# Turning a unit's attention output in one piece behind a value group, and its row maxima once per unit

### What does this kernel compute?

```
mod = (silu(c) @ wmod).reshape(2, 6, 1, 128)      # sa, ca, ga, sb, cb, gb; |ga|, |gb| >= 0.25
h   = layernorm(x) * (1 + ca) + sa
q, k, v = h @ w_q.T, h @ w_k.T, h @ w_v.T          # 16 heads of 8
weights = softmax(q @ k.T * 8 ** -0.5)             # per head, 1024 x 1024
x   = x + ga * (concat(weights @ v) @ w_o.T)
h   = layernorm(x) * (1 + cb) + sb
x   = x + gb * (experts(h) + bias)                 # 8 experts, 128 -> 512 -> 128, gelu, top 2
```

### What was edited?

The output of a unit, four 128 x 128 float32 transposes, was turned in two halves of two transposes, at the ends of the steps 1 and 5 of a unit (in the last pass, from its second unit on, of 0 and 1). Now all four stand together, directly behind the value group of step 1, into one bank, and one ScalarE copy follows. The maxima of the two head pairs were turned and copied separately, four steps apart; now one transpose of twice the rows and one copy serve both, at the place of the second. The ring then has 136 entries in a pass over four units instead of 144, which three doesn't divide; two entries that hold nothing (`SKIPS`, at steps 12 and 28) make it 138.

```diff
-        LAST_OUT = {(3 * KT, "out", 0): 4, (3 * KT + 1, "out", 1): 2}
-        def out_step(q, last, h):
-            return h if last and q >= KT else 1 + 4 * h
+        OUT_STEP = 1
+        LAST_OUT = {(3 * KT + OUT_STEP, "out", 0): 4}
+        SKIPS = (12, 28)
...
-            maxima = [(q, "max", pair) for pair, lead in ((0, LEAD_MA), (1, LEAD_MB))
-                      if (q + lead) % KT == 0 and (not last or q + lead < STEPS)]
-            return exps[:2] + maxima + exps[2:] + [(q, "out", h) for h in range(2) if q % KT == out_step(q, last, h)]
+            maxima = [(q, "max", 0)] if (q + LEAD_MB) % KT == 0 and (not last or q + LEAD_MB < STEPS) else []
+            outs = [(q, "out", 0)] if q % KT == OUT_STEP else []
+            skips = [(q, "skip", 0)] if q in SKIPS else []
+            return exps[:2] + maxima + outs + skips + exps[2:]
...
-                if start_of(i, q, LEAD_MA):
-                    u, t, _ = stream(i, q, LEAD_MA)
-                    send_max_rows(sp, u + 1, t, 0)
                 if start_of(i, q, LEAD_MB):
                     u, t, _ = stream(i, q, LEAD_MB)
+                    send_max_rows(sp, u + 1, t, 0)
                     send_max_rows(sp, u + 1, t, 1)
...
-                src = ps[:, ring_bank(i, q, "out", h), 0:CH // 2].rearrange("p (t j w) -> p t j w", t=CT // 2, j=QH)
-                ac.activation(o_raw[:, h * CT // 2:(h + 1) * CT // 2, :, :], src[:, :, :, 0:VC], ACT.Copy).then_inc(s["o_copied"], 1)
+                src = ps[:, ring_bank(i, q, "out", 0), :].rearrange("p (t j w) -> p t j w", t=CT, j=QH)
+                ac.activation(o_raw[:, :, :, :], src[:, :, :, 0:VC], ACT.Copy).then_inc(s["o_copied"], 1)
...
-                    if p == 1 and start_of(i, q, LEAD_MA):
-                        copy_max(i, q, 0, stream(i, q, LEAD_MA)[0] + 1)
                     if p == 1 and start_of(i, q, LEAD_MB):
-                        copy_max(i, q, 1, stream(i, q, LEAD_MB)[0] + 1)
+                        copy_max(i, q, stream(i, q, LEAD_MB)[0] + 1)
+                    if p == 1 and turned_out(i, q):
+                        copy_out(i, q, turned_out(i, q)[0] + 1)
...
-            def turn_out(i, q, u_next, h):
-                ring_free(pe, i, q, "out", h)
+            def turn_out(i, q, u_next):
+                ring_free(pe, i, q, "out", 0)
                 pe.wait_ge(s["acc_copied"], u_next)
-                for t in range(h * CT // 2, (h + 1) * CT // 2):
-                    mm = pe.transpose(ps[:, ring_bank(i, q, "out", h), t % 2 * P:(t % 2 + 1) * P], o_sb[:, t * P:(t + 1) * P], ident[:, :])
+                for t in range(CT):
+                    mm = pe.transpose(ps[:, ring_bank(i, q, "out", 0), t * P:(t + 1) * P], o_sb[:, t * P:(t + 1) * P], ident[:, :])
                 mm.then_inc(s["o_turned"], 1)
...
                     if value and p == 1:
                         value_tile(i, q)
-                    if p == 1 and start_of(i, q, LEAD_MA):
-                        turn_max(i, q, stream(i, q, LEAD_MA)[0] + 1, 0)
                     if p == 1 and start_of(i, q, LEAD_MB):
-                        turn_max(i, q, stream(i, q, LEAD_MB)[0] + 1, 1)
-                for h in range(2):
-                    if turned_out(i, q, h):
-                        turn_out(i, q, turned_out(i, q, h)[0] + 1, h)
+                        turn_max(i, q, stream(i, q, LEAD_MB)[0] + 1)
+                    if p == 1 and turned_out(i, q):
+                        turn_out(i, q, turned_out(i, q)[0] + 1)
```

More of the change, by code:

```diff
@@ L118, in adaln_block @@
         mparts = sb("mparts", [P, 2, 2, MROWS, CT], BF16)
-        mrow_sb = [sb(f"mrow_sb{n}", [2 * MROWS * CT, P], BF16) for n in range(2)]
+        mrow_sb = sb("mrow_sb", [4 * MROWS * CT, P], BF16)
         probs = sb("probs", [P, PRING, QH, CH])
@@ L202, in adaln_block, with turned_out @@
         TAIL_RING = (0, 1, 4, 5, 7)
-        LAST_OUT = {(3 * KT, "out", 0): 4, (3 * KT + 1, "out", 1): 2}
-        def out_step(q, last, h):
-            return h if last and q >= KT else 1 + 4 * h
-        def turned_out(i, q, h):
-            at = out_step(q, type(i) is int and i > 0, h)
-            return start_of(i, q - at, 0) if q >= 0 and q % KT == at else None
+        OUT_STEP = 1
+        LAST_OUT = {(3 * KT + OUT_STEP, "out", 0): 4}
+        SKIPS = (12, 28)
+        def turned_out(i, q):
+            return start_of(i, q - OUT_STEP, 0) if q >= 0 and q % KT == OUT_STEP else None
         def normalised_out(i, q):
@@ L221, in ring_order @@
             exps = [(q, "exp", p) for p in range(QH) if not last or q + LEAD_COL < STEPS]
-            maxima = [(q, "max", pair) for pair, lead in ((0, LEAD_MA), (1, LEAD_MB))
-                      if (q + lead) % KT == 0 and (not last or q + lead < STEPS)]
-            return exps[:2] + maxima + exps[2:] + [(q, "out", h) for h in range(2) if q % KT == out_step(q, last, h)]
+            maxima = [(q, "max", 0)] if (q + LEAD_MB) % KT == 0 and (not last or q + LEAD_MB < STEPS) else []
+            outs = [(q, "out", 0)] if q % KT == OUT_STEP else []
+            skips = [(q, "skip", 0)] if q in SKIPS else []
+            return exps[:2] + maxima + outs + skips + exps[2:]
         def ring_tables():
             full = [item for q in range(STEPS) for item in ring_order(q, False)]
+            skipped = {item for item in full if item[1] == "skip"}
             assert len(full) % len(RING) == 0
@@ L234, in ring_tables @@
             for last in (False, True):
-                holder = {bank[item]: old for item, old in zip(full, before)}
+                holder = {bank[item]: old for item, old in zip(full, before) if item not in skipped}
                 age = {at: n for n, at in enumerate(holder)}
@@ L238, in ring_tables @@
                     for item in ring_order(q, last):
+                        if item in skipped:
+                            continue
                         if last and q >= KT:
@@ L245, in ring_tables @@
                         holder[at] = item
-                        age[at] = q * 16 + len(age) + ring_order(q, last).index(item)
+                        age[at] = (q + 1) * 16 + ring_order(q, last).index(item)
             return bank, bank_last, past
@@ L263, in ring_done @@
             if kind == "out":
-                return s["o_copied"], 2 * (i * SLOTS + q // KT) + arg + 1
-            return s["m_copied"], 2 * (i * SLOTS + (q + (LEAD_MB if arg else LEAD_MA)) // KT + 1) - 1 + arg
+                return s["o_copied"], i * SLOTS + q // KT + 1
+            return s["m_copied"], i * SLOTS + (q + LEAD_MB) // KT + 1
         def ring_free(eng, i, q, kind, arg):
@@ L344, in send_max_rows @@
         def send_max_rows(eng, v_next, buf, pair):
-            eng.wait_ge(s["m_copied"], 2 * v_next - 1 + pair)
+            if pair == 0:
+                eng.wait_ge(s["m_copied"], v_next)
             for par in range(2):
+                at = MROWS * CT * (2 * pair + par)
                 eng.dma_start(q_buf[buf][HG * par + ROWS:HG * par + ROWS + MROWS, pair, :],
-                              mrow_sb[pair][MROWS * CT * par:MROWS * CT * (par + 1), :]).then_inc(
-                                  s["m_rows_b" if pair else "m_rows_a"], 16)
+                              mrow_sb[at:at + MROWS * CT, :]).then_inc(s["m_rows_b" if pair else "m_rows_a"], 16)
         @block.sync
@@ L491, in split_max @@
                 pool.wait_ge(s["max_done"], 2 + MT * (v_next - 1) + (pair + 1) * MT // 2)
+                if pair == 0 and (type(v_next) is not int or v_next > 1):
+                    pool.wait_ge(s["m_turned"], v_next - 1)
                 pool.tensor_tensor(mparts[:, pair, :, 0, :], negmax[:, pair, :, :], zeros[:, :, :],
@@ L572, in _, with copy_max @@
             modulate(2)
[L574 to L577, removed]
+            def copy_max(i, q, v_next):
+                ac.wait_ge(s["m_turned"], v_next)
+                if type(v_next) is not int or v_next > 1:
+                    ac.wait_ge(s["m_rows_b"], 32 * (v_next - 1))
+                src = ps[:, ring_bank(i, q, "max", 0), :].bitcast(BF16)
+                ac.activation(mrow_sb[:, :], src[0:4 * MROWS * CT, 0:P], ACT.Copy).then_inc(s["m_copied"], 1)
             def gelu(i, n):
@@ L587, in copy_acc, with copy_out @@
                 ac.activation(o_sb[:, :], acc, ACT.Copy).then_inc(s["acc_copied"], 1)
-            def copy_out(i, q, u_next, h):
-                ac.wait_ge(s["o_turned"], 2 * u_next - 1 + h)
-                if h == 0 and (type(u_next) is not int or u_next > 1):
+            def copy_out(i, q, u_next):
+                ac.wait_ge(s["o_turned"], u_next)
+                if type(u_next) is not int or u_next > 1:
                     ac.wait_ge(s["o_made"], u_next - 1)
-                src = ps[:, ring_bank(i, q, "out", h), 0:CH // 2].rearrange("p (t j w) -> p t j w", t=CT // 2, j=QH)
-                ac.activation(o_raw[:, h * CT // 2:(h + 1) * CT // 2, :, :], src[:, :, :, 0:VC], ACT.Copy).then_inc(s["o_copied"], 1)
```

(40 more changed lines are left out.)

### Where does the old version spend its time?

The page is one execution under the profiler, slowest core; times in us unless marked ns, Lnnn a source line. Parts: engine busy times, 40 slices in busy tenths (PEclk is TensorE's granted clock), DMA queues, the critical chain, the costliest instruction groups (busy, mean ns, idle before and its releaser), DMA issues.

```text
span 449.2 us, 8406 instructions
## 1 busy us (share of the span) xinstructions
PE 418.1 (93%) x2470; PEld 126.7 (28%) x2470; DVE 357.3 (80%) x449; ACT 327.0 (73%) x674; POOL 36.9 (8%) x111
## 2 busy tenths in 40 slices
PE   7696889899999999999999999999999999999996
PEld 6421311222222222222222222222222233354442
DVE  6887798899999999999999999899999935243433
ACT  2523357889888888889888888888888889733332
POOL 3024200320000000000000001000000000000000
PEclk9956659999999999999999999999999999999999
DMA  5394080002001100200020010001000250032220
GB/s 155 90 267 93 0 282 0 0 4 56 16 18 34 36 18 2 53 14 18 1 58 26 0 53 14 18 0 53 14 19 0 73 212 23 26 93 70 70 72 23
DMA packets 25578, 23.28 MB, mean 52 GB/s; under 512 B 3778, under 2 KB 22724, under 8 KB 25428
## 3 DMA queue, kind: packets, MB, share of 16 engines
q1 hardware_dynamic: 25120, 22.81, 17.3%
q10 hardware_dynamic: 436, 0.20, 0.2%
HBM read 14.30 MB, written 7.36 MB: 48 GB/s over the span
## 4 chain that ended last, share of the span: by engine, by line
PE 63%; issue 12%; DVE 12%; ACT 9%; DMA 2%; POOL 1%; DVEq 0%; SPq 0%; ACTq 0%; POOLq 0%
PE ps L1025 22%; PE ps L973 13%; PE ps L993 9%; DVE negmax L801 9%; ACT probs L605 8%; PE ps L1053 6%; PE ps L1060 6%; PE ps L933 2%; PE ps L1045 1%; DMA x_sb<-in_L_attn_x_dram 1%; DMA k_buf<-k_rows 1%; PE ps L938 1%; DVE o_rec L809 1%; PE ps L927 1%; POOL resid L472 1%
## 5 line engine op out<-in xcount | busy, mean ns | idle before, releaser
L801 DVE TENSOR_REDUCE negmax<-ps 128x1 f32<-128x1024 f32 x256 | 301.3, 1217 | 31.4 <-PE ps L973 29.5
L605 ACT ACTIVATE probs<-ps 128x512 f32<-128x512 f32 x512 | 269.0, 603 | 39.1 <-PE ps L993 37.8
L993 PE MATMUL ps<-q_buf,k_buf 50*128 50x512 bf16 x512 | 162.3, 388 | 7.9 <-ACT probs L605 4.2
L973 PE MATMUL ps<-k_buf,q_buf 48*128 48x512 bf16 x512 | 152.4, 401 | 9.6 <-DVE negmax L801 7.3
L1025 PE MATMUL ps<-probs,v_st 128*9 128x512 f32 x1024 | 134.7, 598 | 0.0
L973 PEld LDWEIGHTS ps<-k_buf,q_buf 48*128 48x128 bf16 x512 | 35.6, 95 | 146.5 <-DVE negmax L801 98.0
L993 PEld LDWEIGHTS ps<-q_buf,k_buf 50*128 50x128 bf16 x512 | 39.1, 93 | 65.2 <-ACT probs L605 54.5
L826 DVE TENSOR_TENSOR probs<-probs,gate_b 128x512 f32<-128x512 f32 x32 | 22.2, 693 | 34.5 <-ACT probs L583 34.5
L583 ACT ACTIVATE probs<-ps 128x512 f32<-128x512 f32 x32 | 19.1, 597 | 33.8 <-PE ps L1053 33.7
L1053 PE MATMUL ps<-h_t,w_sb 128*128 128x512 f32 x64 | 32.7, 595 | 0.2 <-ACT probs L605 0.2
L1060 PE MATMUL ps<-probs,w_sb 128*128 128x512 f32 x64 | 32.4, 592 | 0.0
(11 more groups left out here) (97 smaller groups left out, 156.9 us busy)
## 6 DMA issues: line engine op xcount, KB each, us to landing
w_sb<-in_L_ffn_w_dram SPq DMA_DIRECT2D x16, 256.0 KB, 2.7
q_buf<-q_rows SPq DMA_DIRECT2D x32, 96.0 KB, 2.2
k_buf<-k_rows SPq DMA_DIRECT2D x16, 192.0 KB, 3.2
gate_b<-gate_rows SPq DMA_DIRECT2D x1, 2048.0 KB, 7.7
q_rows<-split SPq DMA_DIRECT2D x3, 384.0 KB, 3.4
v_st<-v_all SPq DMA_DIRECT2D x8, 144.0 KB, 2.2
x_sb<-in_L_attn_x_dram SPq DMA_DIRECT2D x4, 256.0 KB, 4.8
q_buf<-mrow_sb SPq DMA_DIRECT2D x64, 2.0 KB
```

What stands on the lines that cost most here:

```text
L605: ac.activation(probs[:, kt % PRING, col_head(i, q, p), :], ps[:, ring_bank(i, q, "exp", p), :], ACT.Exp, scale=SCALE).then_inc(s["exp_don ...
L801: v.tensor_reduce(negmax[:, pair, par, t:t + 1], row_scores[m % 2].rearrange("p a k -> p (a k)"), AX.X, ALU.max, negate=True).then_inc(s[" ...
L973: mm = pe.matmul(row_scores[m % 2][:, a, :], q_buf[buf][rows, pair, t * P:(t + 1) * P], k_buf[buf // 2][rows, pair, a * 512:(a + 1) * 512] ...
L993: pe.matmul(ps[:, ring_bank(i, q, "exp", p), :], k_buf[buf // 2][rows, pair, kt * P:(kt + 1) * P], q_buf[buf][rows, pair, :], start=True, ...
```

### How fast was the old version?

| | before |
|---|---|
| median of 3 runs | 450.8 us |
| profiled execution, its time | 451.09 us |
| profiled execution, its span | 449.2 us |
| TensorE matmuls busy | 418.1 us, 93% |
| VectorE busy | 357.3 us, 80% |
| ScalarE busy | 327.0 us, 73% |
| row maxima (L801), 256 | 301.3 us busy, mean 1217 ns |
| exponentials (L605), 512 | 269.0 us busy, mean 603 ns |

### What did the forecast say?

VectorE's row maxima were taken to bound the main loop. Pauses falling 0.4 us a unit over some 13 units gave 5 us, ScalarE's savings under 1 us; forecast 445.5 us, range 441.5 to 450.0.

### Did it help?

Change in run time: +1.8%.

The changed kernel takes 459.32 us (median of 4 runs, 458.44 to 460.88) against 450.83 us before (450.17 to 451.07): a ratio of 1.0184, with a 95% interval of 1.0156 to 1.0213. It is slower, where 445.5 us was forecast.

A forecast was written before the change was run, and what follows sets the result against it.

The forecast's parts named there:

- Output turns: Main loop: the 0.42 us bank wait goes, twice a unit; four transposes, about 0.74 us, leave one pause of about 0.7 us.
- Pauses of 1.28 us a unit fall to about 0.9: VectorE's waits for row scores in the main loop: 0.4 us less a unit, over some 13 units 5 us.
- a saved copy on ScalarE: One 267 ns maximum copy saved a unit, with part of a 237 ns output copy; counts only in last units, under 1 us.
- The third pause: VectorE's pause by the maximum turn, besides the two from output half turns; may remain at 0.2 us a unit.
- The passed-over banks: Ring entries that hold nothing fall behind a value group and should cost nothing.
- The way to be slower that was named: 0.74 us starves VectorE and ScalarE; three-bank ring refills a step later; 1.5 us pauses a unit, 453.5 us; slower: 0.10.

### Why was the prediction wrong?

The change made the kernel slower, 459.32 against 450.83 us, a ratio of 1.0184 (1.0156 to 1.0213), and 1.0131 (1.0093 to 1.0169) when it was timed again. The main cause is that the four small sends which put a unit's row maxima into the query tile now stand one behind another in SyncE's queue. Each holds the queue for 0.61 to 0.64 us; before, two of them left four steps earlier. A column score of the next unit then waits up to 0.6 us for the last one at the front of TensorE's queue, the row scores behind them are late, VectorE gets a new pause of 0.85 us, and a unit of eight steps grows from 20.27 to 20.68 us: 5.0 of the 8.5 us, over the 15 units between the first and the last finished sum. With the same rows carried by two sends instead of four, and turns and copies in number and place as in the change, the kernel took 443.67 us against 452.41 for the kernel before run beside it, and the wait was gone.

- *Output turns: right in size, wrong in one reason.* The prediction held that TensorE waits 0.42 us for a bank before each half turn, that this wait would vanish behind the value group, and that one pause of VectorE of about 0.7 us would replace two of about 0.5. The transposes started as the value group ended, took 0.59 us instead of the 0.74 counted, and left one pause of 0.61. With the output in one piece and the maxima as before the kernel took 445.55 us against 452.41 for the kernel before (ratio 0.9852, 0.9819 to 0.9885), and a unit 19.88 us instead of 20.27. But the 0.42 us was idle time of the weight loads, not of the matmuls: in the kernel before, TensorE's matmuls had 0.0 us of idle time before the 44 transposes of the half turns from 120 to 340 us, and a half turn began 0.31 us after the pair of scores before it, where pairs of scores follow each other in 0.22 us and a value group follows a score in 0.32. So at most some 0.09 us of it was a wait (an estimate from these figures), perhaps none. Of the 0.39 us that the output gained a unit, 0.15 is the shorter turn; how the rest divides no run shows.
- *Pauses of 1.28 us a unit fall to about 0.9: right for the output, wrong for the change.* They were 0.83 us a unit with the rows carried by two sends, and 1.67 in the change. The sum was made from three pauses that the old trace had; it had no term for one that it hadn't.
- *The failing step: the maxima once per unit were counted only as a saved copy on ScalarE.* The prediction put them down as under 1 us saved in the last units, and never asked when the rows had to be in the query tile. With the maxima once per unit and the output turned as before, the kernel took 460.54 us against 452.41 for the kernel before (1.0204, 1.0156 to 1.0251), and the unit 21.05 us, 0.78 more than before. The saving isn't seen in the change: from the start of VectorE's last row maximum to the end of the span it is 89.2 us before and 89.5 after. The old trace showed a pair of sends that took 1.27 us in the queue, and the time at which the column score ran. With the landing 1.67 us after the last send was begun, as in the trace after the change, the rows were there only about 0.6 us ahead of need (an estimate), and two more sends take 1.3. Holding back two sends in the kernel before, with its turns and copies in number and place unchanged, was enough to bring the wait (0.52 us) and a unit of 20.97 us. The 466.3 us of that kernel, against 452.2, also hold two pauses of ScalarE of some 2 us, which stay unexplained.
- *The third pause, put down to the maximum turn: wrong, and small.* It is 0.21 us after the change, in a step that has no maximum turn any more, and 0.22 with two sends. In all these timelines it falls one step behind the step, of 2.57 us, in which ScalarE copies the finished sum into `o_sb`. It was counted at 0.2 us and stayed at 0.2.
- *The passed-over banks, said to cost nothing: right as far as seen.* They cost nothing that the timelines show; the kernel with both of them and two sends is, at 443.67 us, the fastest here.
- *The way to be slower that was named did not happen.* It was a ring that takes a step more to refill after the output's piece; the step after it took 2.38 us, as a plain one.
- *Not of the change: the start.* In the first pair of profiles 2.7 us of the difference lay before the first finished sum (90.1 against 87.4 us). In the second profile of the same changed kernel that sum was copied at 85.9 us, and the units took 307.1 us against 307.2. The last 0.7 of the 8.5 us lie outside the profiled span. What lets the start differ between executions of one program is open; TensorE stood at 1.2 GHz until about 79 us in the one and until about 66 us in the other.

The Trainium skill's page DMA: Bandwidth & Descriptors (Issuing engines are not separate DMA queues) says that the time to initiate a DMA is usually small beside the DMA itself. In this trace it isn't: one issue took 0.61 to 0.64 us of the 1.67 us from its begin to its landing, and four in a row took 2.60 us.

### What carries over to other kernels?

When several small pieces of work are merged into one at the latest of their places, look up what followed each of them: here the DMA sends of the row maxima weren't merged, only bunched at the deadline. Small sends cost their queue by the piece here (0.61 us for 2 KB, 0.62 for 4 KB), so lay the data out so that one send carries them, before or together with merging what feeds them. And before summing what waits will vanish, list the deadlines that the moved work has to meet and read their slack from the old trace; a wait of zero there may be a slack of half a microsecond.

### What did the runs show of the hardware that was not expected?

- A send's time in SyncE's queue did not follow its size: 0.61 us for 2 KB from `mrow_sb` (8 rows to 2 rows), 0.62 us for 4 KB (16 rows to 2 rows), but 0.32 us for the 96 KB loads of `q_buf` from `q_rows`.
- A ScalarE copy of 32 rows took what one of 16 took (268 and 267 ns), and one of 144 columns 291 ns against 237 for 72.
- Before the output's transposes the trace gives the weight load 0.86 us of idle time "until ScalarE's exponentials". The same 0.86 us stands before the row scores' weight loads behind the value groups that no maximum turn follows, there put down to VectorE: it is what is left of the group's 0.98 us after its own eight loads (0.12 us), and no wait. TensorE's matmul timeline shows that, with the transposes starting as the group ends. The 0.42 us before the half turns of the kernel before is of the same kind: the matmuls stood idle for 0.0 us there.
- The same program's start differed by 4.2 us between two executions (first sum at 90.1 and 85.9 us), with the granted clock at half its full value for some 13 us longer in the later one.
